# Attention and FP4 feed-forward layer on 8 cores: softmax division placed later, gate weight loads spread, first projections and x1 reloads moved

**Profile.** How to read it: one execution, slowest core, us unless ns; L and a number is a source line. 1 busy time by engine, 2 the same in 40 slices (tenths; PEclk the granted TensorE clock), 3 DMA queues, 4 the chain that set the end, 5 groups by cost and what they waited for, 6 DMA issues and landing times.

```text
span 1474.5 us, 18837 instructions; the slowest of 8 cores (1459.5 to 1474.5 us)
## 1 busy us (share of the span) xinstructions
PE 1209.6 (82%) x5787; PEld 466.7 (32%) x5856; DVE 1054.0 (71%) x1408; ACT 694.8 (47%) x803; POOL 193.7 (13%) x387
## 2 busy tenths in 40 slices
PE   3867878878887776878877648968999999999993
PEld 1322223222222222222222112324444444444441
DVE  2586677877876777767867524758998887888871
ACT  1055767777766676767776623221122113212221
POOL 2001102111111110111111102320011001100101
PEclk9988989999999898978998758999999999999997
DMA  9465325333343254343333682697334332433321
GB/s 149 75 151 112 95 79 129 86 101 116 108 105 97 79 123 101 96 120 94 108 114 86 155 247 78 223 279 223 80 80 109 91 80 78 113 80 80 105 60 53
DMA packets 179317, 167.33 MB, mean 113 GB/s; under 512 B 141842, under 2 KB 141842, under 8 KB 178324
## 3 DMA queue, kind: packets, MB, share of 16 engines
q1 hardware_dynamic: 164132, 127.97, 32.2%
q0 software_dynamic: 15088, 38.16, 10.8%
HBM read 111.30 MB, written 34.34 MB: 99 GB/s over the span
## 4 chain that ended last, share of the span: by engine, by line
DMA 28%; DVE 26%; PE 25%; issue 14%; POOL 3%; ACT 2%; DVEq 1%; POOLq 0%; SPq 0%; ACTq 0%
PE ps L1028 11%; DMA recD<-rec_scr 8%; DMA cD<-den_scr 6%; PE ps L1097 6%; DMA rec_scr<-cR 4%; DMA den_scr<-AV 4%; DVE attnT L636 3%; PE ps L590 3%; DVE AV L613 2%; DVE qr L234 2%; DVE fr L234 2%; PE ps L470 2%; DVE Q L457 2%; DVE SD L521 2%; PE ps L421 2%
## 5 line engine op out<-in xcount | busy, mean ns | idle before, releaser
L562 ACT ACTIVATE PT<-ps,tab 128x1024 bf16<-128x1024 f32 x384 | 409.6, 1117 | 154.6 <-PE ps L470 153.5
L590 PE MATMUL ps<-PT,V 128*128 128x512 bf16 (+1 forms) x1243 | 319.5, 362 | 43.0 <-DVE AV L613 29.1
L470 PE MATMUL ps<-Q,KT 64*128 64x512 bf16 (+1 forms) x1280 | 219.0, 365 | 140.4 <-DVE SD L521 131.5
L426 PE MATMUL ps<-xTs,wqk 128*128 128x512 bf16 x499 | 156.2, 424 | 36.2 <-DMA xTs<-xT 17.3
L1028 PE MATMUL ps<-wgT,x1qT 128*128 128x512 bf16 (+1 forms) x768 | 170.0, 365 | 9.5 <-DMA x1qT<-x1q 8.5
L1028 PE MATMUL ps<-wuT,x1qT 128*128 128x512 bf16 (+1 forms) x768 | 169.4, 364 | 7.1 <-DVE hb L1043 7.1
L470 PEld LDWEIGHTS ps<-Q,KT 64*128 64x128 bf16 x1280 | 51.4, 95 | 341.7 <-issue 341.4
L590 PEld LDWEIGHTS ps<-PT,V 128*128 128x128 bf16 x1280 | 92.8, 101 | 208.4 <-issue 192.3
L1097 PE MATMUL ps<-wdT,hqT 128*128 128x512 bf16 x704 | 154.6, 379 | 2.7 <-DMA hqT<-hq 2.7
L636 DVE TENSOR_TENSOR attnT<-AV,recD 64x512 bf16<-64x512 f32 x64 | 43.9, 686 | 106.7 <-DMA recD<-rec_scr 105.6
L1038 ACT ACTIVATE sg<-ps 128x512 f32<-128x512 f32 (+1 forms) x96 | 51.5, 555 | 128.4 <-PE ps L1028 114.0
(11 more groups left out here) (80 smaller groups left out, 1264.6 us busy)
## 6 DMA issues: line engine op xcount, KB each, us to landing
ring<-x_scr SPq DMA_DIRECT2D x32, 512.0 KB, 4.8
wst<-wg SPq DMA_DIRECT2D x22, 512.0 KB, 4.4
wst<-wu SPq DMA_DIRECT2D x22, 512.0 KB, 3.9
wst<-wd SPq DMA_DIRECT2D x16, 704.0 KB, 4.5
recD<-rec_scr POOLq DMA_DIRECT2D x64, 128.0 KB, 3.2
out<-ring POOLq DMA_DIRECT2D x16, 512.0 KB, 6.2
wg_scr<-wtr SPq DMA_DIRECT2D x22, 256.0 KB, 2.0
wu_scr<-wtr SPq DMA_DIRECT2D x22, 256.0 KB, 3.3
```

The source lines that it names most:

```text
L426: fn = lambda e, i=i, w=w: e.matmul(out=pt, lhsT=w[:, i, :], rhs=xT[:, c, i, :], start=(i == 0), stop=(i == NCT - 1))
L470: return op(TE, a, lambda e: e.matmul(out=out, lhsT=KT[hp % 2][r0:r0 + 64, kt * 128:(kt + 1) * 128], rhs=QR[u % 3][n][r0:r0 + 64, q0:q1], ...
L562: f = op(AC, k0, lambda e: e.activation(out=PT[ri], in_=src, func=AF.Exp, scale=scl), need)
L590: tok = op(TE, ka, lambda e, h=h, k=k, c0=c0, q0=q0, w=w: e.matmul(out=ps_ab[h][:, q0:q0 + w], lhsT=VV[g][:, k, hp % 4, 8 * h:8 * h + 128] ...
```

**Timings so far.**

| quantity | value |
|---|---|
| median of 3 runs | 1480.77 us (1480.5 to 1484.01) |
| the profiled execution's own time | 1476.12 us |
| its span on the slowest core | 1474.5 us (cores 1459.5 to 1474.5) |
| TensorE matmul busy | 1209.6 us, 82% |
| VectorE busy | 1054.0 us, 71% |
| ScalarE busy | 694.8 us, 47% |
| 300 to 500 us (attention): PE, DVE, ACT busy | 163.5, 151.5, 146.3 of 200 us, PE clock 0.96 |
| 850 to 875 us (last units): PE, DVE, ACT busy | 5.9, 8.0, 3.8 of 25 us, DMA share 0.93 |
| 975 to 1000 us (gate and up begin): PE, DVE busy | 11.2, 7.8 of 25 us, DMA share 1.04 |
| L636 (division): x64, first and last start | 130.4 and 915.2 us |

**Computes.**

```python
# x: (8, 2048, 1024) f32, 16 heads of 64
q = (x @ Wq.T + bq).reshape(B, T, H, hd)     # k, v likewise
scores = einsum('bqhd,bkhd->bhqk', q, k) * hd ** -0.5
scores = scores * exp(-alpha * |i - j|)
attn = softmax(scores, axis=-1)
x = layernorm(x + (attn @ v) @ Wo.T + bo)
# feed-forward, intermediate size 2816; each matrix operand is quantized to FP4
# and back in blocks of 16 along its last dimension
fp4_linear = lambda x, w: einsum('bsk,nk->bsn', fp4(x), fp4(w))
h = silu(fp4_linear(x, w_gate)) * fp4_linear(x, w_up)
out = layernorm(x + fp4_linear(h, w_down))
```

**Modification.**

1. In `put_norm` the two division instructions of a unit get the key ka + 14.0 instead of ka + 9.5, ka being the key of the unit's last AV product; the last unit keeps ka + 23.
2. The 23 first projections get keys that begin at -48 instead of -60; the first unit's keys begin near 0, and the quantization of weights is laid from -18 on.
3. The six loads of gate's weights (wgT), all at unit 30 step 1 with one common list of waits, get keys from unit 24 to unit 30 and each its own waits, by the buffers that it overwrites. The load of wo goes from unit 30 step 1 to step 9.
4. The first two reloads of x1 with their quantization (`start_x1`) are begun after row tiles 4 and 6 of the output projection instead of 7 and 10.

```diff
@@ put_norm
-            km = ka + 9.5 if u < NU - 1 else ka + 14.0 + 9.0
+            km = ka + 14.0 if u < NU - 1 else ka + 14.0 + 9.0
@@ first projections
-            put_proj(job, [-60.0 + 2.0 * i] * 8, bi=(4, 5, 0, 1, 2, 3)[i % 6])
+            put_proj(job, [-48.0 + 2.0 * i] * 8, bi=(4, 5, 0, 1, 2, 3)[i % 6])
@@ weight loads
-        t_wo = op(PO, at(30, 1), lambda e: e.dma_start(
+        t_wo = op(PO, at(30, 9), lambda e: e.dma_start(
             out=wo, in_=wo_h.rearrange("p (c d) -> p c d", d=D)), [t_pj], sem=d_wo, k=16)
...
         for c, (n0, nn) in enumerate(SEG):
-            t_wg[c] = op(SP, at(30, 1) + c, lambda e, n0=n0, nn=nn: e.dma_start(
+
+            a, was = ((at(30, 1), [t_pj]), (at(24, 5), [v_tok[(1, NTT - 1)]]),
+                      (at(25, 5), [av_last[3]]), (at(26, 5), [av_last[3]]),
+                      (at(28, 9), [av_last[3], slot_last[6]]),
+                      (at(30, 5), [slot_last[6], q_last[29]]))[c]
+            t_wg[c] = op(SP, a, lambda e, n0=n0, nn=nn: e.dma_start(
                 out=flat(wgT[:, n0:n0 + nn]), in_=wgs_r[:, n0:n0 + nn, :]),
-                [t_pj, slot_last[6], av_last[3], q_last[29]] + t_wgu, sem=d_wg[c], k=16)
+                was + t_wgu, sem=d_wg[c], k=16)
@@ output projection
-            if tt == 7:
+            if tt == 4:
                 start_x1(0, pe[0])
-            if tt == 10:
+            if tt == 6:
                 start_x1(1, pe[0])
```

**Predicted.** The prediction took VectorE's order in attention as the bound, its division waiting for recD ahead of the decay product. Gains of 50 + 8 + 18 + 5 = 81 us lead from 1480.8 to 1400 us, range 1365 to 1440.

**After the run.** Faster: a run takes 7.7% less time than it did.

The changed kernel takes 1368.47 us (median of 4 runs, 1364.21 to 1371.09) against 1482.39 us for the kernel before timed beside it: ratio 0.9233, 95% interval 0.9199 to 0.9266, faster by about 113 us. Some executions of every kernel here fall in a slower state with a lower granted clock; the ratios and intervals leave them out, while the medians count them (one of the four before, 1566.89 us). The profiled execution has a span of 1367.6 us on its slowest core, core 0, which was also the slowest before (1474.5 us). So the two traces differ by 106.9 us, and they can be laid beside each other stage by stage. The last column is the gain in the mean of all eight cores, because core 0 is not in every stage like the others.

What follows compares the result with a forecast made beforehand.

Steps and rivals of the forecast that it cites:

- three of the four terms: Gains summed over the kernel: 50 us in attention's middle, 8 at the start, 18 in the last units, 5 from the x1 reload.
- the forecast's first step: In attention, VectorE's order is the bound: its division heads the queue waiting for recD, 84.8 us over 28 units.
- only 50 of those 75 us: Middle attention units: recD wait falls from 84.8 to about 10 us; 50 of 75 us counted as gained.
- already 82% busy: Middle attention units: some of the freed wait reappears as waits of TensorE, which is 82% busy.
- The wait for cD was to grow by 15 us: Middle attention units: faster steps let cD come relatively later, so the reciprocal's wait, 40.6 us, grows by perhaps 15 us.
- The start: 8 us forecast: Before the first decay product: 15 us of quantization starves TensorE; projections 12 steps later move it between evacuations, saving 8 us.
- The last units: 18 us forecast: Last attention units: spread gate loads and later key take about 18 of 50 us that reciprocal and division wait.
- the way to a slower kernel: Units 24 to 28: 1 MB gate loads lengthen denominators' transfers, reciprocal waits as division did; about 1485 us, chance 0.03 slower.
- The x1 reload: 5 us forecast: First gate product: the earlier x1 reload takes most of its 7.8 us wait; 5 us counted.

**Why the prediction was right, and what it sized wrong.**

The forecast was 1400 us with a range of 1365 to 1440; the kernel takes 1368.47. The direction and the main mechanism hold, and the gain, forecast at 81 us, is 113 us (107 between the two profiles). The time is near the lower end of the range because three of the four terms were too small.

**The main cause: VectorE's division waited for recD ahead of everything behind it.** This was the forecast's first step. recD is the reciprocals of the softmax sums, sent through DRAM and back, and VectorE takes its program in order. Moving only the division's key from 9.5 to 14 steps gave 73 us (ratio 0.950); putting only that key back in the changed kernel left just 18 us of the gain (0.988). Two runs settle that it is the wait and not the place: with the key left at 9.5 and the division made to multiply by data already there, the kernel took 1368.9 us, 105 us less; with the key at 14 and the quantization kept as it was laid before, 1406.0 us against 1401.5 with it re-laid. The key alone (73 us) and the other three parts alone (18 us) do not add up to the whole. With only the first projections put back the whole change was no better than the key alone (ratios 0.9495 and 0.9502), so the rest comes with the projections' move; the paragraphs on cD and on the start say where.

**The step that was sized wrong: how much of the freed wait comes back elsewhere.** The forecast let the division's 84.8 us of waiting in the middle fall to about 10, which it did (12.3), and then counted only 50 of those 75 us: 15 were to go to a longer wait for cD and the rest to new waits of TensorE, "already 82% busy". Measured on the 28 middle units, 61.9 us were gained on core 0 and 68.5 in the mean of the eight cores. The wait for cD did not grow at all. TensorE's new waits are there and larger than the 10 us left for them, 31 us in all of attention (AV products waiting for the evacuation, 29.1 to 59.8 us), but the scores' wait for the decay product fell by 99.5 us, more than the division's own. And TensorE's 82% was less of a limit than it looked: the granted clock of core 0 rose from 0.920 to 0.956 on average, and TensorE's busy time fell by 22 us at the same work.

**The wait for cD was to grow by 15 us.** cD holds the softmax sums, for which VectorE's reciprocal waits. That wait did not grow: on core 0 it was 69.8 us before, 65.2 with the later key alone, 46.8 with the whole change. The 15 us were taken from faster steps alone. With only the first projections put back in the changed kernel the wait was 65.8 us again, and the middle units took 631 us in the mean of the eight cores instead of 623; with only the gate loads put back it stayed at 48.0. So this wait fell with the projections' move, which the forecast had counted at the start alone. The move re-lays the quantization; that the work in front of the reciprocal is what changed was not shown.

**The start: 8 us forecast, 12.6 measured.** The mechanism was right: 15 us of quantization stood between the last first projection and the first unit. After the change the scores follow the last evacuation at once, and it is nearly all of the 15 us that is saved, not half. With the projections alone put back the gap returned and the first decay product started 11.3 us later in the mean of the eight cores.

**The last units: 18 us forecast, 30.7 measured, and half of the reason given was wrong.** The later key alone shortened units 29 to 31 from 95 to 80 us. Spreading the gate loads takes some 10 us more there, but units 21 to 28 become 10 us longer by it, and with the loads put back together the kernel took 1367.1 us, as the changed one does. The spreading moved a collision; the two ran on two chips whose kernels before differ by 0.8%, so a gain of that size is neither shown nor excluded. That the denominators' transfers would be lengthened by the spread loads was in the forecast, as the way to a slower kernel; it happened (cD 2.8 us instead of 2.2 in the mean of those units), but cost only those 10 us.

**The x1 reload: 5 us forecast, and none shown.** Between the first product with wo and the first gate product 4.2 us were gained on core 0 and as much on core 5, but on the other six the stage became 1 to 5 us longer, and in the mean of the eight cores this stage took 74.6 us before and 75.5 after. The gate product no longer waits for x1qT (7.8 us before on core 0, 4.0 in the mean), but 10.6 instead of 7.1 us for hb behind it. No run had this part alone, and in the kernel with the later key alone, where the reload was not moved, the wait for x1qT was already down to 3.7 us on core 0. So the number agrees by luck of the core, and what the reload is worth is open.

Also open: why the kernel whose division waits for nothing is 33 us faster than the one with only the later key. Its last 17 us of waiting for recD are gone, and its AV products wait 15 us less for the evacuation, in front of which the moved division stands; that fits, but was only read from the traces. It is also about as fast as the whole change (1368.9 and 1368.5 us, on two chips), with none of the other three parts.

**What to carry to other kernels.**

On an engine that takes its program in order, an instruction that waits for a chain of DMAs costs its wait to everything behind it, so the idle time of other engines (here 131.5 us before the scores) is the price to look at, not only the waiter's own. Give such an instruction a place by the time its data takes to land, and look at what stands right behind the new place: here the next evacuation, the wait for which doubled, about half of it even where the division had not moved. Spreading a burst of loads over earlier stretches that wait for the same small transfers shortened the stretch that had it by 10 us and lengthened the others by as much; look at both before counting it. And read a stage on all cores before crediting it to a part of a change: the 4 us of the reload's stage stood on two cores of eight.

The Trainium skill, "DMA: Bandwidth & Descriptors", section "Rules for kernel authors", says to issue a DMA early, compute, and wait on its semaphore late. The traces agree: with the wait 4.5 steps later and nothing else changed by hand, the wait for recD fell from 105.6 to 17.1 us.

**What the runs showed of the hardware.**

A transfer of 4 KB can take seven times as long beside large loads. The same cD transfer, two lines of the chain of the kernel before, first in a calm stretch, then while the gate loads (0.75 to 1 MB each), the 2 MB load of wo and loads of x were going out:

```profile
436.55 2.03 DMA cD<-den_scr
```

```profile
841.30 15.08 DMA cD<-den_scr
```

The gate loads themselves took 21.2 us from issue to landing (median) together before the change and 6.9 us spread after it, yet putting them back together did not lengthen the kernel (1367.1 and 1368.5 us).

TensorE's granted clock was lower where TensorE had less to do. In the stretch of 850 to 875 us before, with TensorE busy for 5.93 of 25 us, the granted clock was 0.50, the lower level of 1.2 GHz; from 123 to 733 us of the kernel after it was 0.95, against 0.92 from 141 to 808 us of the kernel before. The Trainium skill, "TensorE: Matmul & The Clock Gate", section "What's actually happening", has the throttled state as the default and activity as what releases it; these stretches agree.
